# Decoder layer on one core: second row's projections into free banks among the first row's halved queries, and the second cross-attention step's store and the first one's load inside the first block

**Profile.** One profiled execution on the slowest core, in us unless ns is written; L12 is line 12 of the kernel. 1 busy time (PEld: TensorE's weight loads), 2 busy tenths in 40 slices (PEclk: granted clock), 3 DMA queues, 4 the chain that ended last, 5 costly groups with the idle time before them and its releaser, 6 DMA issues.

```text
span 958.1 us, 17529 instructions
## 1 busy us (share of the span) xinstructions
PE 920.2 (96%) x5488; PEld 792.8 (83%) x5496; DVE 727.6 (76%) x1556; ACT 607.6 (63%) x2229; POOL 561.2 (59%) x591
## 2 busy tenths in 40 slices
PE   6899998998999999999999999999999999999987
PEld 5777776677888888888888888888888888888776
DVE  6688888747777777777777777777777777788985
ACT  3688888637656766675566666656766676565541
POOL 6332233337856755686568557855765686558742
PEclk8799999999999999999999999999999999999999
DMA  5000020047765565566656655765566556654431
GB/s 209 12 12 12 13 78 23 1 112 266 229 216 174 172 204 198 174 190 209 216 168 202 213 164 173 231 211 175 167 216 198 167 172 207 213 177 145 153 127 56
DMA packets 101164, 149.84 MB, mean 156 GB/s; under 512 B 11856, under 2 KB 77392, under 8 KB 98896
## 3 DMA queue, kind: packets, MB, share of 16 engines
q1 hardware_dynamic: 101072, 148.71, 48.7%
HBM read 87.85 MB, written 60.82 MB: 155 GB/s over the span
## 4 chain that ended last, share of the span: by engine, by line
PE 68%; DVE 4%; POOL 3%; ACT 2%; DMA 1%; issue 1%; SPq 0%; DVEq 0%; POOLq 0%
PE ps_y L74 17%; PE ps_q L74 17%; PE ps_kv L74 17%; PE ps_o L74 8%; PE ps_s L74 8%; POOL pT_raw L1129 1%; ACT ps_s L1205 1%; PE ps_f L74 1%; DMA p_scratch<-p_blocks 1%; POOL wo_lo L1117 1%; DVE neg_max L1285 0%; DVE p L1297 0%; POOL qT_lo L1122 0%; DVE p_blocks L1301 0%; DVE x L1312 0%
## 5 line engine op out<-in xcount | busy, mean ns | idle before, releaser
L1205 ACT ACTIVATE ps_s<-ps_s,bias,q_rms 128x256 f32<-128x256 f32 x256 | 136.7, 535 | 138.2 <-DVE bias L1289 138.2
L1122 POOL TENSOR_TENSOR qT_lo<-qk_raw,qT_hi 128x512 fp32r<-128x512 f32 x64 | 84.8, 1325 | 202.3 <-ACT qT_hi L1217 202.3
L1129 POOL TENSOR_TENSOR pT_raw<-pT_raw,pT_hi_sb 128x1024 fp32r<-128x1024 f32 x63 | 151.7, 2408 | 6.7 <-ACT pT_hi_sb L1211 6.5
L125 ACT ACTIVATE q_squares<-ps_q 128x128 bf16<-128x128 f32 x256 | 67.4, 277 | 115.1 <-DVE qk_blocks L151 115.1
L74 PE MATMUL ps_y<-wo_hi,oT_hi 128*128 128x512 f32 x252 | 99.7, 396 | 4.0 <-DVE oT_lo L1316 4.0
L74 PE MATMUL ps_q<-wq_lo,xT_hi 128*128 128x512 f32 x256 | 102.2, 399 | 0.0
L74 PE MATMUL ps_q<-wq_hi,xT_hi 128*128 128x512 f32 x256 | 101.9, 398 | 0.0
L74 PE MATMUL ps_q<-wq_hi,xT_lo 128*128 128x512 f32 x256 | 101.5, 396 | 0.0
L1301 DVE STREAM_TRANSPOSE p_blocks<-p 128x512 f32<-128x512 f32 x128 | 91.1, 711 | 13.3
L74 PE MATMUL ps_y<-wo_hi,oT_lo 128*128 128x512 f32 x252 | 99.3, 394 | 0.0
L74 PE MATMUL ps_y<-wo_lo,oT_hi 128*128 128x512 f32 x252 | 99.0, 393 | 0.0
(11 more groups left out here) (233 smaller groups left out, 2920.0 us busy)
## 6 DMA issues: line engine op xcount, KB each, us to landing
p_scratch<-p_blocks SPq DMA_DIRECT2D x64, 512.0 KB, 3.0
pT_raw<-p_scratch SPq DMA_DIRECT2D x256, 128.0 KB, 3.0
qk_scratch<-qk_blocks SPq DMA_DIRECT2D x64, 384.0 KB, 3.5
qk_raw<-qk_scratch SPq DMA_DIRECT2D x256, 96.0 KB, 2.9
raw_wq<-in_x_wq SPq DMA_DIRECT2D x8, 1024.0 KB, 7.6
raw_wo<-in_x_wo SPq DMA_DIRECT2D x8, 1024.0 KB, 7.8
raw_wkv<-in_x_wkv SPq DMA_DIRECT2D x8, 512.0 KB, 5.0
ctx_raw<-in_ctxT SPq DMA_DIRECT2D x8, 256.0 KB, 2.6
```

Source lines behind the costliest of these rows:

```text
L125: i = act.activation(x["q_squares"][:, g, :], x["ps_q"][:, g * XD:(g + 1) * XD], ACT.Square, scale=XD ** -0.5, accum_out=x["q_mean"][:, g: ...
L1122: pool.tensor_tensor(qT[1][:].rearrange("p g (i c) -> p g i c", i=4), qk_raw[s % 2][:, :, 0:XG, :].rearrange("p i g c -> p g i c"), f32(qT ...
L1129: pool.tensor_tensor(raw, f32(raw), f32(pT_hi_sb[:].rearrange("p i t x -> p (i t x)")), ALU.subtract).then_inc(pT_lo, 1)
L1205: e = act.activation(scores, scores, ACT.Exp, bias=bias[:, g:g + 1], scale=q_rms[:, s % 4, g:g + 1], accum_out=total[:, g:g + 1])
```

**Timings so far.**

- time, median of 3 runs: 957.28 us (956.24 to 959.95)
- the profiled execution's own time: 959.85 us
- its span in the trace: 958.1 us
- granted TensorE clock, mean: 0.986 of full speed
- TensorE matmul busy: 920.2 us (96%)
- VectorE busy: 727.6 us (76%)
- ScalarE busy: 607.6 us (63%)
- GpSimd busy: 561.2 us (59%)
- TensorE's share of the chain that ended last: 68%

**Task.**

```python
x = x + attn(layernorm(x))            # rope, causal, 32 query heads and 8 key heads of 16, @ Wo.T
x = x + xattn(layernorm(x), context)  # keys/values from concat([context, latents]): 256 keys per row
                                      # 32 query heads, 8 key/value heads of 128, q and k rms-normed
x = x + einsum('bsi,oi->bso', x, dequantised_4bit) + bias
```

**Modification.** At the start: the first row's queries are projected into bank `ps_pT[0]` and rotated, split and (for the first two tiles) transposed in two halves of 16 heads. The second row's normalised input is split at once; its keys and values are projected into `ps_pT[1]` after eight more warm-up transposes, before the first row's key tiles, and its queries into `ps_o`, in two halves on either side of the first row's first two score tiles. The low part of the output weights moves from VectorE to GpSimd, behind the second row's rotation; the statistics of rows 2 to 7 are made in three groups of two.

At the seam: the load of cross step 0 and the store of step 1 move to the end of the first block, with the blocked queries, query sums and root of step 1. Step 1's query projection precedes the last row's transposes, and step 2's key/value projection comes at the end of the first block. `qk_raw0` and some semaphores are allocated with the shared memory.

```diff
 # sync, end of the first block
             step_queries_keys_out(sp, mem, io, 0)
+            step_queries_keys_in(sp, mem, io, 0)
+            step_queries_keys_out(sp, mem, io, 1)
 # gpsimd
-            rotate_queries(0)
+            rotate_queries(0, 0)
             rotate_keys(0)
-            rstd_1(2, slice(2, B))
+            rotate_queries(0, 1)
+            rstd_1(2, slice(2, 4))
...
             for m in range(1, B + 2):
                 if m < B:
                     rotate_keys(m)
+                if m == 1:
+                    rstd_1(3, slice(4, 6))
+                if m < B:
                     rotate_queries(m)
...
+                if m == 1:
+                    output_weights_low()
+                    rstd_1(4, slice(6, B))
...
             step_k_rms(pool, mem, 1)
+            step_q_rms(pool, mem, 1)
 # scalar
-                if after:
-                    queries_high(n + 1)
-                if now:
-                    exps(n, 3)
-                if n + 2 < B:
-                    xn_high(n + 2)
                 if n == -1:
+                    xn_high(1)
+                    queries_high(0, 0)
                     act.wait_ge(wo_in, 16)
                     act.activation(wo[0][:], raw_qo[:], ACT.Copy).then_inc(wo_hi, 1)
+                    queries_high(0, 1)
+                elif after:
+                    queries_high(n + 1)
+                if now:
+                    exps(n, 3)
+                if now and n + 2 < B:
+                    xn_high(n + 2)
                 if now:
                     exps(n, 4)
+                if n == -1:
+                    key_tiles(0)
                 if after:
                     query_tiles(n + 1, 0)
+                if after and now:
                     key_tiles(n + 1)
...
                 if after:
                     query_tiles(n + 1, 1)
+                if n == -1:
+                    exps(0, 0)
+                if after:
                     query_tiles(n + 1, 2)
                 if n >= 1:
                     x2_high(n - 1)
+                if n == B:
+                    step_query_sums(act, mem, 1)
 # vector
-                if after:
+                if n == -1:
+                    rope_queries(0, 0)
+                    rope_keys(0)
+                    xn_low(1)
+                    pad_values(0)
+                    queries_low(0, 0)
+                    rope_queries(0, 1)
+                elif after and now and n > 0:
                     rope_queries(n + 1)
-                if n == -1:
-                    rope_keys(0)
-                    pad_values(0)
...
                 if n == -1:
                     dve.wait_ge(x_in, 16)
-                    statistics(range(2, B))
+                    statistics(range(2, 4))
+                    queries_low(0, 1)
                 if after:
                     key_tiles(n + 1)
...
-                if n == B:
-                    step_values_low(dve, mem, 1)
                 if n >= 1:
                     normalised_2(n - 1)
                 if n == B:
+                    step_values_low(dve, mem, 1)
                     step_keys_blocked(dve, mem, 1)
+                    step_queries_blocked(dve, mem, 1)
...
+                if later:
+                    rope_keys(n + 2)
                 if n == -1:
+                    pad_values(1)
                     maxima(0, 0)
                     maxima(0, 1)
...
                 if n == -1:
-                    dve.wait_ge(wo_hi, 1)
-                    dve.tensor_tensor(wo[1][:], raw_qo[:], f32(wo[0][:]), ALU.subtract).then_inc(wo_lo, 1)
+                    rope_queries(1)
...
                 if after:
                     maxima(n + 1, 2)
+                if n == -1:
+                    statistics(range(4, 6))
 # tensor
             project_keys_values(0)
             xn_transposed(1)
+            for i in range(WARM_UP // 4):
+                pe.transpose(ps_s[1][:, 0:P], ident[:], ident[:])
+            project_keys_values(1)
             pe.wait_ge(consts, 2)
...
                 if n == -1:
                     query_tiles(0, 1)
+                    second_row_queries(0)
                     scores(0, 0)
+                    scores(0, 1)
+                    second_row_queries(1)
                     query_tiles(0, 2)
-                    scores(0, 1)
...
-                if later:
+                if later and now:
                     project_keys_values(n + 2)
...
-                if later:
+                if later and now:
                     project_queries(n + 2)
...
             first_keys_values(pe, mem, 1)
-            xn2_transposed(B - 1)
             pe.wait_ge(mem["q_blocked"], 1)
             pe.wait_ge(mem["q_mean_ok"], 1)
             first_queries(pe, mem, 1)
+            xn2_transposed(B - 1)
+            pe.wait_ge(ctx_lo, 3)
+            pe.wait_ge(mem["v_lo"], 2)
+            pe.wait_ge(mem["k_ok"], 2)
+            first_keys_values(pe, mem, 2)
 # second block
-            queries_keys_in(0)
+            step_queries_keys_in(sp, mem, io, 1)
             load(raw_wkv, "x_wkv", wkv_in, 1)
-            step_queries_keys_out(sp, mem, io, 1)
-            queries_keys_in(1)
...
-            step_q_rms(pool, mem, 1)
...
-            step_query_sums(act, mem, 1)
...
-            step_queries_blocked(dve, mem, 1)
...
-            project_keys_values(2)
             project_queries(2)
```

More of the change, by code:

```diff
@@ L178, in step_queries_keys_out, with step_queries_keys_in @@
     sp.dma_start(io["qk_scratch"][s % 2], x["qk_blocks"][:].rearrange("p j x c -> p (j x c)")).then_inc(x["qk_stored"], 16)
+def step_queries_keys_in(sp, x, io, s):
+    wait(sp, x["qT_lo"], s - 1)
+    wait(sp, x["kT_lo"], s - 1)
+    sp.wait_ge(x["qk_stored"], 16 * (s + 1))
+    quadrants = io["qk_scratch"][s % 2].rearrange("(i r) (j x) -> j r i x", i=4, j=4)
+    for j in range(4):
+        sp.dma_start(x["qk_raw"][s % 2][R * j:R * j + R].rearrange("p i x c -> p i (x c)"),
+                     quadrants[j]).then_inc(x["qk_loaded"][s % 4], 16)
 def self_attention(nc, mem, io):
@@ L192, in self_attention @@
     TILE = (0, 1, None, 2, 3, None)
+    HALVES = (slice(0, H // 2), slice(H // 2, H))
     with ExitStack() as ctx:
@@ L261, in self_attention, with kv_bank @@
         block = ctx.enter_context(nc.Block())
+        def kv_bank(m):
+            return ps_pT[1] if m == 1 else ps_w
         def total_columns(k):
@@ L333, in _, with rotate_queries @@
             rstd_1(1, slice(1, 2))
[L335 to L339, removed]
+            def rotate_queries(m, half=None):
+                rows = slice(0, H) if m else HALVES[half]
+                pool.wait_ge(q_roped, m + 2 if m else half + 1)
+                if m:
+                    pool.wait_ge(q_lo, m + 1)
+                pool.tensor_tensor(rot[:, rows, :], rot_c[:, rows, :], rot_s[:, rows, :], ALU.add).then_inc(q_rot, 1)
             def rotate_keys(m):
@@ L370, in cross_weights_low, with output_weights_low @@
                 pool.tensor_tensor(w[1][:], raw[:], f32(w[0][:]), ALU.subtract).then_inc(xw_lo, 1)
-            rotate_queries(0)
+            rotate_queries(0, 0)
             rotate_keys(0)
-            rstd_1(2, slice(2, B))
+            rotate_queries(0, 1)
+            rstd_1(2, slice(2, 4))
+            def output_weights_low():
+                pool.wait_ge(wo_hi, 1)
+                for g in range(G):
+                    i = pool.tensor_tensor(wo[1][:, g, :], raw_qo[:, g, :], f32(wo[0][:, g, :]), ALU.subtract)
+                i.then_inc(wo_lo, 1)
             pool.memset(mem["rms_eps"][:], RMS_EPS).then_inc(mem["eps_ok"], 1)
@@ L383, in _ @@
                     if m < B:
-                        pool.wait_ge(q_lo, m + 1)
+                        pool.wait_ge(q_lo, m + 2)
                     context(m - 1)
+                if m == 1:
+                    output_weights_low()
+                    rstd_1(4, slice(6, B))
                 if m == B:
@@ L400, in xn_high, with queries_high @@
                 act.activation(xnT[0][:], ps_t[:], ACT.Copy).then_inc(xn_hi, 1)
-            def queries_high(m):
-                act.wait_ge(q_rot, m + 1)
+            def queries_high(m, half=None):
+                rows = slice(0, H) if m else HALVES[half]
+                act.wait_ge(q_rot, m + 2 if m else half + 1)
                 wait(act, qTu_ps, 2 * m)
                 wait(act, qTt_ps, 2 * m)
-                act.activation(q_stack[:, :, 0:2, :], rot[:, 0:H, :].unsqueeze(2).broadcast_to([P, H, 2, HD]),
+                act.activation(q_stack[:, rows, 0:2, :], rot[:, rows, :].unsqueeze(2).broadcast_to([P, rows.stop - rows.start, 2, HD]),
                                ACT.Copy).then_inc(q_hi, 1)
@@ L454, in _ @@
                 now, after = 0 <= n < B, n + 1 < B
-                if after:
+                if n == -1:
+                    xn_high(1)
+                    queries_high(0, 0)
+                    act.wait_ge(wo_in, 16)
```

(81 more changed lines are left out.)

**After the run.** Change in run time: -1.1%.

The changed kernel takes 947.26 us (median of 6 runs, 946.54 to 950.69), against 957.24 us for the kernel before measured beside it (median of 6). The ratio is 0.9893, 95% interval 0.9876 to 0.991: faster by 10.0 us.

The account below looks back on a forecast made before the run. The prediction took TensorE, busy 96% of the span, to bound the kernel. The start's 4.3 us plus the seam's 2.5 us made 6.8 us, so 957.3 becomes 950.5 us, range 946 to 955.5.

Parts of the forecast that it names:

- The start was counted at 4.3 us: Start: key/value projection and half the query projection fill TensorE's gaps; 4.4 of 6.1 us should leave, counted as 4.3.
- ScalarE may take back what the halves give: Start: halving the first row's queries may give some tenths; ScalarE's output-weight conversion between the halves may take them back.
- The seam was counted at 2.5 us: Seam between the two blocks: 3.6 us gained, less an estimated 1.1 us given back, leaves 2.5 us.
- The 3.6 us: Seam: query projection fills the 1.91 us wait, third step's key/value projection moves ahead, conversions need about 3 us: 3.6 us.
- An estimated 1.1 us given back: Seam: all engines also finish the second step's query sums and root before the block ends, costing 1.1 us.
- The later stages have the same work and only shift: Stages behind the seam: same work, merely moved earlier; no further gain was counted.
- The strongest other side: Added conversions and stores before first scores and block's end make ScalarE or seam the later path: 960 us; slower 0.04.

Follow-up runs that it names:

- the first set: The first four experiments, timed beside the kernel before on one chip, where the kernel before has a median of 958.55 us.

**Why the prediction was right, and where its sum was short.**

Forecast was a faster kernel, 950.5 us, between 946 and 955.5. It took 947.26 us against 957.24: 10.0 us less where 6.8 were counted. The sign and the main mechanism, projections moved into TensorE's waits, were right; one of the two sizes, the seam's, was off by a factor of two, and the granted clock was in neither.

**The main cause of the 10.0 us is that TensorE's waits at the start and at the seam are filled with moved projections, and the two gains add.** With only the start changed the kernel was 5.0 us faster (ratio 0.9948), with only the seam changed 5.7 us (0.994).

**The start was counted at 4.3 us and gave 5.0** (interval 3.5 to 6.4); with the new seam in place it was worth 5.2 (ratio 0.994 with only the seam changed, 0.9886 with both, there without the eight added transposes). The count was the second row's projections (6.1 us ahead of the first row's third score tile) less the half of the query projection that stays there (1.7 us), and a tenth for ScalarE. The trace of the changed kernel has that tile 8.8 us earlier. Of this 0.6 us is an earlier start of the whole execution, and beside the moved projections the rest has two more reasons. The kernel before idled 4.93 us, in which the granted clock fell to half (1.2 of 2.4 GHz), and it averaged 0.62 and 0.53 of full speed in the two stretches from 16 to 32 us; in the changed kernel it was 1.00 from 16 to 24 us. And with the first row's queries in two halves the tiles and scores begin earlier (21.59 us in place of 25.39). Up to 1.5 us of the 8.8 is scatter: in two other kernels with the old start that tile stood at 32.19 and 33.03 us in place of 33.68, and the clock was up again sooner there (0.69 and 0.62 in place of 0.53 from 24 to 32 us). At the end of the self-attention rows the lead was 6.0 to 8.0 us, so of the rest, too, more was seen than reached the median. The clock alone is worth little there: with 56 transposes of the identity in the same two gaps, in the old order, it stayed at 1.00, the tile stood 3.4 us earlier (0.6 of it the earlier start), and the kernel took the same time as before (ratio 0.9997, ten runs). A longer wait for ScalarE's exponentials (2.19 us in place of 1.92) and longer first waits of the second block are what its trace shows in the way. "ScalarE may take back what the halves give" was right in kind: behind the start, the changed kernel waits 1.93 us for ScalarE's exponentials, as the kernel before did (1.92 us).

The Trainium skill, TensorE: Matmul & The Clock Gate, section "Part 1: The HAM clock gate", says that a throttled clock is the default and activity releases it, and that the cost of warming up is under 1% of a typical span. The rows agree: the clock fell in the 4.93 us gap and stayed at full speed with the gap filled, and the filling was worth nothing that 10 runs could show.

**The seam was counted at 2.5 us and gave 5.7 (interval 3.5 to 8.0); this is the term that was mis-sized.** It was 3.6 us less a deduction of 1.1 us.
- The 3.6 us up to the first cross-attention scores came out, in each of four executions with the new seam, but only half of it for the reasons given. The wait of 1.91 us for the last normalised row is filled, as forecast. The other 1.6 us is the granted clock, of which the forecast said nothing: behind that wait it was 0.79 over 8 us and the query projection's matmuls took 4.17 us, without the wait 1.00 and 2.57 us. The third step's key/value projection, put ahead of the block's end, takes nothing from TensorE, which makes it on either side. So the 3.6 was right partly by luck. No run holds the clock at the old seam, so what the clock is worth there in the median is not shown.
- "An estimated 1.1 us given back", because all engines must finish the second step's sums and root before the block ends, failed. GpSimd's root ended at 194.00 us and TensorE restarted at 194.49, after a wait of 0.67 us in place of 0.48: 0.2 us given back.
- "The later stages have the same work and only shift" failed too. They have the same work, but other waits. From the first cross scores to the end the kernel before took 749.1 us; with the new seam it was 747.5 to 747.8 us in three executions. (With only the start changed it was 754.7 us and with the gaps filled 751.9 us, each in the slowest of ten executions.) In the kernel before, the stores of steps 1 and 2 went out 0.5 us behind weight loads of 512 KB and 1 MB, and landed after 4.8 and 6.8 us; the probabilities' store behind them landed after 5.2 us in place of 3.4, and TensorE waited 2.2 us for the first probabilities in place of 0.7. Two runs bear on the queue as the reason. With just the two stores put ahead of the two loads in the kernel before, the second store landed in 2.6 us, the wait for the probabilities was 0.8 us, the stretch shrank to 747.6 us, and the kernel was 1.5 us faster (ratio 0.9984, interval 0.9973 to 0.9995). With the 1 MB load held back until right ahead of the third store in the changed kernel, the store took 9.3 us and the stretch 750.5 us in the profiled execution, but the median did not move (947.2 us). So the order in the queue is shown to be worth about 1.5 us in the kernel before. With the 3.6 us this makes 5.1 of the 5.7 us; the rest is within the interval.

The Trainium skill, DMA: Bandwidth & Descriptors, section "Queues, rings and completion order", says that each DMA engine takes the descriptors of one issuing engine's ring in order. The traces agree: the same 384 KB store took 2.6 us ahead of the loads and 6.4 to 9.3 us right behind one of 1 MB.

**The strongest other side**, added conversions that make ScalarE or the seam the later path and 960 us, did not come. ScalarE was done with the second half of the queries at 20.1 us, with the key tiles at 20.7 and with the first query tiles at 21.3, and the first scores began at 21.59 us, right behind TensorE's first half of the second row's query projection (21.50).

**What stays open**: why the same program's store lands early in one execution and late in another; how the start's gain behind the old seam splits between the clock and the order; and how much of the scatter is the clock. Over the 19 runs of the kernel before in the first set, the longer ones had the lower mean granted clock (954.90 us at 0.995, 961.20 at 0.984), which may be cause or consequence of longer waits.

**What to carry to other kernels.**

A gap of the bounding engine is worth filling with work taken from a stretch where nothing waits; filling the start's gaps with idle work to hold the clock brought nothing here. Price a wait with what runs behind it: the 1.9 us wait at the seam was followed by a projection that took 1.6 us longer. At the seam of two stages read the DMA queue too, in the order of issue: a small store that something waits for belongs ahead of a large load that nothing wants yet (1.5 us in the kernel before; in the changed kernel the median did not notice). And an "only shifts" for the stages behind a change is a claim to test: compare the stretch from a milestone to the end in both traces.

**What the runs showed of the hardware.**

- A 384 KB store landed 2.6 us after its issue with no large load just ahead of it, and 6.4, 6.8, 8.2 and 9.3 us after it when issued 0.5 us behind a load of 1 MB (four executions). Right behind a load of 512 KB it took 4.8, 5.7 and 6.9 us (three executions).
- TensorE idle for 1.50 us kept the granted clock at 1.00 in its stretch; the idle 4.93 us of the kernel before stood in stretches of 0.62 and 0.53. Behind 1.93 us idle a pair of 256-column score matmuls took 0.75 us in place of 0.47 (the changed kernel at 29.66 and 21.59 us).
- Behind 1.9 us idle at the old seam the granted clock was 0.79 over a stretch of 8 us in four executions, and twelve 512-column matmuls took 4.1 to 4.2 us from the first start to the last; without the idle time 1.00 and 2.57 us.
- A whole block change, from GpSimd's last instruction to TensorE's next, took 0.5 us.
